# Another order for the stretch between the projections and the chunk loop of a state-space layer, on all engines

**Profile.** How to read it: one execution, slowest core, us unless ns; L and a number is a source line. 1 busy time by engine, 2 the same in 40 slices (tenths; PEclk the granted TensorE clock), 3 DMA queues, 4 the chain that set the end, 5 groups by cost and what they waited for, 6 DMA issues and landing times. The chain is left out here.

```text
span 266.9 us, 4390 instructions; the slowest of 8 cores (264.8 to 266.9 us)
## 1 busy us (share of the span) xinstructions
PE 232.8 (87%) x1535; PEld 192.2 (72%) x1535; DVE 169.1 (63%) x360; ACT 157.0 (59%) x307; POOL 135.1 (51%) x172
## 2 busy tenths in 40 slices
PE   7793999989659999679899799988999889999971
PEld 7682887788547566548659545466999789999971
DVE  3782135986856999976547524365437967776764
ACT  6548367243745678683535898846596275567421
POOL 5041922536601976575692264483772545785302
PEclk9999599999999999988999999999999999999998
DMA  6994000000000000000079920000003456350001
GB/s 172 355 321 164 1 2 2 0 0 2 0 2 2 0 1 0 0 1 2 0 206 295 336 111 4 0 2 2 0 2 109 147 218 227 74 174 2 1 0 39
DMA packets 3333, 19.88 MB, mean 74 GB/s; under 512 B 1008, under 2 KB 1264, under 8 KB 2032
## 3 DMA queue, kind: packets, MB, share of 16 engines
q1 hardware_dynamic: 3312, 19.61, 22.3%
HBM read 19.34 MB, written 0.26 MB: 73 GB/s over the span
## 5 line engine op out<-in xcount | busy, mean ns | idle before, releaser
L86 PE MATMUL ffn_bank<-ffn_xT_hi,all_w_lo 128*128 128x256 f32 (+2 forms) x136 | 39.3, 289 | 0.0
L320 POOL TENSOR_TENSOR all_w_lo<-all_w,third_w_hi 128x512 fp32r<-128x512 f32 x16 | 22.3, 1425 | 14.9 <-ACT third_w_hi L316 14.9
L320 POOL TENSOR_TENSOR all_w_lo<-all_w,ffn_w_hi 128x512 fp32r<-128x512 f32 x16 | 22.1, 1413 | 14.5 <-ACT ffn_w_hi L316 14.5
L437 ACT ACTIVATE ffn_h_hi<-ffn_h 128x512 fp32r<-128x512 f32 x16 | 10.1, 632 | 28.2 <-DVE ffn_h L519 28.2
L86 PEld LDWEIGHTS ffn_bank<-ffn_xT_hi,all_w_lo 128*128 128x128 f32 (+1 forms) x136 | 25.4, 187 | 0.6
L1299 POOL TENSOR_TENSOR ffn_h_lo<-ffn_h,ffn_h_hi 128x512 fp32r<-128x512 f32 x14 | 18.9, 1353 | 8.0 <-ACT ffn_h_hi L1353 7.9
L84 PE MATMUL ffn_bank<-ffn_xT_hi,ffn_w_hi 128*128 128x256 f32 x64 | 18.3, 287 | 2.0 <-DVE ffn_h L519 2.0
L891 POOL TENSOR_TENSOR attn_at<-attn_at,attn_tri 128x256 f32<-128x256 f32 (+1 forms) x12 | 10.9, 917 | 17.8 <-ACT attn_at L951 17.8
L84 PE MATMUL ffn_bank<-ffn_xT_hi,third_w_hi 128*128 128x256 f32 x64 | 18.3, 286 | 1.1 <-DVE ffn_xT_lo L250 0.7
L522 DVE TENSOR_TENSOR ffn_h_lo<-ffn_h,ffn_h_hi 128x512 fp32r<-128x512 f32 x16 | 11.7, 734 | 11.2 <-ACT ffn_h_hi L437 11.2
L85 PE MATMUL ffn_bank<-ffn_xT_lo,third_w_hi 128*128 128x256 f32 x64 | 18.1, 283 | 0.0
(11 more groups left out here) (376 smaller groups left out, 768.0 us busy)
## 6 DMA issues: line engine op xcount, KB each, us to landing
all_w<-w SPq DMA_DIRECT2D x8, 1536.0 KB, 8.8
all_w<-w SPq DMA_DIRECT2D x1, 3216.0 KB, 18.5
attn_staged<-w SPq DMA_DIRECT2D x3, 512.0 KB, 8.5
all_w<-w SPq DMA_DIRECT2D x1, 1024.0 KB, 20.1
all_x<-x SPq DMA_DIRECT2D x2, 256.0 KB, 3.5
attn_staged<-w SPq DMA_DIRECT2D x1, 280.0 KB, 6.4
out<-all_x SPq DMA_DIRECT2D x2, 128.0 KB, 1.7
all_carry<-carry SPq DMA_DIRECT2D x1, 0.5 KB, 9.6
```

Of the source, the lines that this page charges most:

```text
L86: return pe.matmul(out, w_lo, x_hi, start=False, stop=stop, skip_group_check=True)
L320: return eng.tensor_tensor(self.lo[:, at, cols], self.staged[:, at, cols], self.hi[e % len(self.hi)][:, cols], ALU.subtract)
```

**Old kernel.**

| | us |
|---|---|
| median of three runs | 268.7 (268.52 to 269.18) |
| the profiled execution's own time | 268.58 |
| its span, slowest core | 266.9 (cores 264.8 to 266.9) |
| busy in the span: TensorE, VectorE, ScalarE, GpSimd | 232.8, 169.1, 157.0, 135.1 |

**Reference program.**

```python
u_n = layer_norm(u, ln_w, ln_b)
proj = u_n @ in_proj_w.T                    # z (512), x (512), B (128), C (128), dt (8)
B, C = rms_norm(B, bnorm_w), rms_norm(C, cnorm_w)
dA = softplus(dt + dt_bias) * -exp(A_log)   # log decay of each token and head
y = ssd_chunked(x, dA, B, C)                # sums over earlier tokens, decayed by exp(cumsum differences)
y = (y + x * D) * silu(z)
attn = u + y @ out_proj_w.T
x = x + layernorm(attn)
...                                          # routed FFN, squared attention, top-p experts
```

**Modification.** The shared list of steps gets another order: `RA` moves from the end of the stretch to its beginning, the state updates `ST` and the multiplications `M` stand between the exponentials `EL`, and the projection of z comes after all but one of them. On ScalarE the eight scaled copies of B and C move from `NORM` into `DA`, around the copy that negates the cumulative sum, and the four weight splits move into `G` and the first `M`. On GpSimd the skip products `x * D` move from `BC` to the steps `ZP`. On TensorE the three kinds of matmul of one `EL` change their order, the one with the negated sum last, with the waits moved to match. No instruction is added or taken away.

```diff
--- before.py
+++ after.py
@@ -1639,28 +1639,30 @@
             yield "DA", 0
             yield "XP", 3
             yield "DECAY", 0
-            for n in range(2):
-                yield "EL", n
+            yield "RA", 0
+            yield "EL", 0
+            yield "EL", 1
             yield "BC", 0
-            for n in range(2, 4):
-                yield "EL", n
+            yield "EL", 2
+            yield "EL", 3
             yield "G", 0
             yield "WL", 0
-            for n in range(4, 2 * NT):
-                yield "EL", n
+            yield "EL", 4
+            yield "ST", 0
             yield "M", 0
+            yield "EL", 5
+            yield "EL", 6
+            yield "ST", 1
+            yield "M", 1
+            yield "EL", 7
             for f in range(KI):
                 yield "ET", f
-            yield "M", 1
-            yield "ST", 0
+            yield "M", 2
+            yield "ST", 2
+            yield "WL", 1
             for f in range(KI):
                 yield "ZP", f
-            yield "WL", 1
-            yield "M", 2
-            yield "ST", 1
             yield "M", 3
-            yield "ST", 2
-            yield "RA", 0
             for t in range(NT):
                 yield "Y", t
                 if t >= 1:
@@ -1803,17 +1805,17 @@
                             pool.tensor_tensor(heads(xdec[:, t_, :]), heads(xs[:, t_, :]),
                                                decay[:, KEY_DECAY, t_, :].unsqueeze(2).broadcast_to([P, H1, D1]),
                                                ALU.mult).then_inc(sems["xdec"], 1)
-                        for t_ in range(NT):
-                            pool.wait_ge(sems["xs"], t_ + 1)
-                            pool.tensor_tensor(heads(skip(t_)), heads(xs[:, t_, :]),
-                                               rows[:, 0, :].unsqueeze(2).broadcast_to([P, H1, D1]), ALU.mult)\
-                                .then_inc(sems["skip"], 1)
                     if what == "ST" and t:
 
                         pool.wait_ge(sems["st"], t)
                         pool.tensor_tensor(heads(sd), heads(st[:, t - 1, :]),
                                            decay[:, STATE_DECAY, t, :].unsqueeze(2).broadcast_to([P, H1, D1]),
                                            ALU.mult).then_inc(sems["sd"], 1)
+                    if what == "ZP":
+                        pool.wait_ge(sems["xs"], t + 1)
+                        pool.tensor_tensor(heads(skip(t)), heads(xs[:, t, :]),
+                                           rows[:, 0, :].unsqueeze(2).broadcast_to([P, H1, D1]), ALU.mult)\
+                            .then_inc(sems["skip"], 1)
                     if what == "Y":
                         split_next_lo(range(t + 1 if t else 0, t + 2))
                     if what == "N1":
@@ -1843,6 +1845,13 @@
                    .then_inc(sems["sel"], 1)
                 split_hi(range(1))
                 act.activation(rows[:, 2, :], rows[:, 2, :], ACT.Exp).then_inc(sems["sp_act"], 1)
+
+                def take_bc(tiles):
+                    for t in tiles:
+                        for j, out in enumerate((bt, ct)):
+                            act.activation(out[:, t, :], bank_of("bcd", t)[:, j * STATE:(j + 1) * STATE], ACT.Copy,
+                                           scale=norm[:, t, j:j + 1]).then_inc(sems["bc"], 1)
+
                 def squares(tiles):
                     for t in tiles:
                         act.wait_ge(sems["dt_raw"], t + 1)
@@ -1871,18 +1880,18 @@
                         act.wait_ge(sems["sp_dve"], 1)
                         act.activation(dts[:, 3], dts[:, 2], ACT.Ln).then_inc(sems["sp_act"], 1)
                         squares([2, 3])
-                    if what == "NORM":
-                        act.wait_ge(sems["bc_rstd"], 1)
-                        for t_ in range(NT):
-                            for j, out in enumerate((bt, ct)):
-                                act.activation(out[:, t_, :], bank_of("bcd", t_)[:, j * STATE:(j + 1) * STATE], ACT.Copy,
-                                               scale=norm[:, t_, j:j + 1]).then_inc(sems["bc"], 1)
-                        split_hi(range(FIRST, len(PIECES)))
                     if what == "DA":
                         act.wait_ge(sems["da_turned"], 1)
                         act.activation(da_hi[:, :], cum_bank[0:2 * E2, :], ACT.Copy).then_inc(sems["da_hi"], 1)
+                        act.wait_ge(sems["bc_rstd"], 1)
+                        take_bc(range(2))
                         act.wait_ge(sems["cum"], 1)
                         act.activation(less[:, :], cum[:, :], ACT.Copy, scale=-1.0).then_inc(sems["less"], 1)
+                        take_bc(range(2, NT))
+                    if what == "G":
+                        split_hi(range(FIRST, FIRST + 2))
+                    if what == "M" and t == 0:
+                        split_hi(range(FIRST + 2, len(PIECES)))
                     if what == "DECAY":
                         act.wait_ge(sems["decay_full"], 1)
                         act.activation(decay[:, :, :, :], bank_of("decay")[:, 0:2 * NT * H1]
@@ -2122,19 +2131,20 @@
                             ins.then_inc(sems[name + "_full"], 1)
                     if what == "EL":
                         out = claim(pe, "el", t)
+                        pe.wait_ge(sems["sel"], 2)
+                        pe.wait_ge(sems["const"], 6)
+                        pe.matmul(out[:, :], ident_r[:, :], never[:, :].unsqueeze(1).broadcast_to([P, HEADS, P]),
+                                  start=True, stop=False, skip_group_check=True)
                         pe.wait_ge(route_const.s_sel, 1)
-                        pe.wait_ge(sems["sel"], 2)
-                        pe.wait_ge(sems["less"], 1)
-                        pe.wait_ge(sems["const"], 6)
+                        pe.wait_ge(sems["cum"], 1)
                         chunk, heads_ = group(t)
                         tokens = slice(chunk * P, (chunk + 1) * P)
-                        pe.matmul(out[:, :], ident_r[:, :], never[:, :].unsqueeze(1).broadcast_to([P, HEADS, P]),
-                                  start=True, stop=False, skip_group_check=True)
-                        pe.matmul(out[:, :], less[:, tokens], sel[:, heads_, :].rearrange("p h l -> p (h l)"),
-                                  start=False, stop=False, skip_group_check=True)
                         for i in range(HEADS):
-                            ins = pe.matmul(out[:, i * P:(i + 1) * P], sel[:, heads_.start + i, :], cum[:, tokens],
-                                            start=False, stop=True, skip_group_check=True)
+                            pe.matmul(out[:, i * P:(i + 1) * P], sel[:, heads_.start + i, :], cum[:, tokens],
+                                      start=False, stop=False, skip_group_check=True)
+                        pe.wait_ge(sems["less"], 1)
+                        ins = pe.matmul(out[:, :], less[:, tokens], sel[:, heads_, :].rearrange("p h l -> p (h l)"),
+                                        start=False, stop=True, skip_group_check=True)
                         ins.then_inc(sems["el_full"], 1)
                     if what == "ET":
                         pe.matmul(claim(pe, "et", t)[:, :], sel_f[:, 2 * t:2 * t + 2, :].rearrange("p a d -> p (a d)"),
```

**Forecast.** The prediction took first-layer engines to wait for one another in turn, not for one busy engine; 4.2 + 1.5 + 1.0 - 0.8 = 5.9 us saved ahead of the chunk loop gave 262.8 us, range 260.6 to 265.6.

**After the run.** The edit saved 2.6% of the run time.

The changed kernel took 261.76 us (median of four runs, 260.82 to 263.34) against 268.61 us before on the same chip: a ratio of 0.9736, with a 95% interval of 0.9696 to 0.9777. That is 6.9 us less. In a few executions the cores of a die show a lower granted clock and the time is longer (279.85 to 283.9 us in three of the runs for the experiments); the medians count them, the ratios leave them out.

A forecast was written before the change was run, and what follows sets the result against it.

The forecast's parts named there:

- the earlier start: First layer, turned decays to first masked-exponent matmul: ScalarE takes them at once, so the chain ends some 4.2 us earlier.
- the clock: The 6.20 us stretch behind TensorE's wait, at granted clock 0.51, shrinks by a quarter, about 1.5 us, if the clock stays full.
- the add-norm input: VectorE, between state updates and first gating multiply: 2.60 us moved into idle time frees perhaps 1 us.
- new waits: 0.8 us set against the gain, where transposes, late weight splits and GpSimd's skip products come close to their users.
- the main mechanism: First layer: ScalarE takes the turned decays before its copies and splits, so TensorE hardly idles before the first masked-exponent matmul.
- The bound given, half of the stretch: Most that the 6.20 us stretch behind TensorE's wait could shrink if its clock stays full.
- The other side: State updates or splits block exponentials, TensorE idles in pieces, clock falls to 0.51 through projections: about 270 us; slower 0.06.

**Why the prediction came out, and where its steps were off.**

The forecast was 262.8 us (260.6 to 265.6), faster; measured were 261.76 us against 268.61 before, and 261.01 us in a second set of runs. Its sum was 4.2 us for the earlier start, 1.5 for the clock, 1.0 for the add-norm input, less 0.8 for new waits: 5.9 us. The direction and the main mechanism held; two terms were mis-sized, one was put down to too narrow a cause, and one gain was not seen. The numbers below are times between points of the traces, as means of the eight cores; the turn is the matmul that turns the log decays, and the exponentials' stretch runs from the first masked-exponent matmul to the chunk loop.

- **The main cause is ScalarE's program order.** The turned decays lay ready at 20.3 us, but ScalarE made eight scaled copies and four weight splits first and took them at 24.48 us, while TensorE idled for 4.59 us. With ScalarE's order alone changed the kernel took 262.02 us against 268.85, that is 6.8 us of a gain that was 6.9 and 7.8 us in the two sets of runs of the whole change; with that one part undone in the changed kernel it took 266.44 us. The Trainium skill, "TensorE: Matmul & The Clock Gate", section "Architectural detail", calls ScalarE's queue strict FIFO. The trace agrees: an operand that was ready waited 4.2 us behind work that the cumulative sums did not need.

- **The earlier start was read rightly at 4.2 us.** From the turn to the first masked-exponent matmul it was 7.63 us before and 3.48 with ScalarE's order alone, 4.15 us less. The chain from ScalarE's copy to that matmul kept its length, 2.33 us before and 2.36 after on the slowest core of each; only its start moved, to the moment when its input was ready.

- **The clock was mis-sized: 1.5 us forecast, 2.3 measured.** With 16 filler matmuls in TensorE's wait in the kernel before, which leave the wait as long as it was, the exponentials' stretch took 18.18 us instead of 20.49. So the idle time cost 2.31 us behind its end (1.6 to 3.0 on single cores), beside its own length. The estimate had taken a quarter of a 6.20 us stretch and gave no reason for that share, although it had TensorE set the pace there. TensorE was busy all through it, and on one core 46 matmuls fitted into these 6.20 us where there had been 32. The bound given, half of the stretch, held. In the first profile of the changed kernel the clock was granted at 0.81 on some cores, and the exponentials' stretch came to 18.78 us; in the second, at 1.00, to 18.16.

- **The 0.8 us of new waits did not come.** At a granted clock of 1.00 the exponentials' stretch took 18.16 us with the whole change and 18.19 with ScalarE's order alone; with the whole change TensorE was busy for 18.20 of 18.20 us on core 1. The copies and splits between the exponentials held nothing up, and neither did the skip products, moved to the end on GpSimd.

- **The add-norm input: size right, cause too narrow.** The forecast was 1.0 us because it leaves VectorE's last stretch before the first gating multiply. The time from the first residual matmul to the next stage did fall by 1.08 us, from 22.15 to 21.07. But with the add-norm input put back at its late place in the changed kernel it stayed short (21.06 us) and the kernel took 260.26 us. The move alone, in the kernel before, shortened it just as much (21.08 us). The state updates and multiplications, most of which the new list makes before the projection of z instead of after it, empty VectorE's queue as well, by VectorE's timeline; one of the two moves would have been enough. And of the input's 2.60 us some 1.2 were spent beside weight splits on GpSimd: elsewhere it took 1.37.

- **Not foreseen: 0.6 us from the start of the first masked-exponent matmul.** It came 2.84 us after the turn with the whole change (second profile) and 3.48 with ScalarE's order alone. In the change the mask matmul and those with the sums come before the one with the negated sums, so TensorE works while ScalarE negates. With ScalarE's old order put back in the changed kernel the matmuls with the sums started 6.82 us after the turn, 0.8 us sooner than the first masked-exponent matmul did before. That the matmul order gives the 0.6 us is read from these traces; no run changed that order by itself.

- **The other side, 270 us by blocked exponentials and a clock that falls again, did not happen.** In the second profile of the changed kernel TensorE had no idle time at all between the decay matmuls and the chunk loop.

At full clock the parts come to 4.15 + 0.64 + 2.33 + 1.08 = 8.2 us, which is the 55.28 us from the turn to the next stage before, less 47.08 in the second profile; they are differences of the same stretches, so that they add up proves nothing further. The time fell by 7.8 us there, and by 6.9 in the first set of runs, in whose profile the lower clock took back 0.9 us (48.02 us). The forecast's terms, 5.9 us, were thus too small by 2.3 us together, and that 262.8 us came within about 1 us of the first median is in part luck.

**What to carry to other kernels.**

When an engine idles for microseconds, look at what the engine that releases it did meanwhile: if it worked on something that is needed later, the order is the fault, and the gain is the time that the ready input lay waiting (4.2 us here); the chain behind it keeps its own length. Where that idle engine is TensorE, add what it loses behind the wait, read from the matmuls at either clock, and take all of it where TensorE is busy throughout. Work that is moved off a path may be off it already by another part of the same change: count such a gain once.

**What the runs showed of the hardware.**

TensorE's wait cost more than its length: 2.31 us in the stretch behind it, on average over the cores. Before, the granted clock behind 4.59 us of idling was 0.51 over 6.20 us on one core, which is the level of 1.2 GHz for nearly all of that stretch; with the wait filled it was 1.00, that is 2.4 GHz, in the same window of another core, where it had been 0.63.

A third value was seen, 0.81, in the first profile of the changed kernel, on six of the eight cores. The windows view of core 4 and of core 6, which sit on the same die, around the end of the projections:

```profile
18.50:21.50 3.00, 3.00 (x17) 2.35 (x16) 1.55 (x3) 1.68 (x6) 2.24 (x2) 0.85 0.96 323
21.50:26.00 4.50, 4.50 (x31) 4.24 (x30) 1.98 (x5) 3.88 (x10) 2.76 (x4) 0.81 0.77 296
```

```profile
18.50:21.50 3.00, 3.00 (x20) 2.50 (x19) 1.85 (x3) 2.11 (x7) 1.91 (x2) 1.00 0.97 314
21.50:26.00 4.50, 4.50 (x35) 4.18 (x34) 1.46 (x5) 3.97 (x11) 3.18 (x4) 1.00 0.78 297
```

Core 4 did 31 matmuls where core 6 did 35, in a stretch in which TensorE has no idle time on either. From the first masked-exponent matmul to the loop core 4 took 20.11 us and core 6 took 18.15. The Trainium skill, "TensorE: Matmul & The Clock Gate", Part 1, tells of a peak-current limiter that takes a whole die to 13/16 of the clock, which is 0.81. The value agrees; that it takes the whole die does not agree with core 6 at 1.00. In the other three profiles with the early start (the changed kernel again, the same with the add-norm input late, ScalarE's order alone) the clock was 1.00 there on all cores, so what set it off stays open.
